# Attention with one output bank for both halves of the queries, and the copy of the second half moved ahead of two masks

### What does this kernel compute?

```python
# x: 2 x 1024 x 512, 32 query heads, 8 key/value heads, head size 16
scores = jnp.einsum('bqhd,bkhd->bhqk', xq, xk) / math.sqrt(HEAD_DIM)
scores = jnp.where(causal[None, None], scores, -jnp.inf)
probs = jax.nn.softmax(scores.astype(jnp.float32), axis=-1).astype(xq.dtype)
out = jnp.einsum('bhqk,bkhd->bqhd', probs, xv).reshape(b, s, N_HEADS * HEAD_DIM)
return out @ Wo
...
x = _layernorm(x + _L0_attn_ref(x, Wq, Wk, Wv, Wo), axis=-1)
x = _layernorm(x + _L0_ffn_ref(x, ...), axis=-1)      # mixture of 16 experts, top 2, and a shared one
```

### What was edited?

The tile out_ps has 512 columns in place of 1024, so both halves accumulate into the same bank. The first matmul of half 1 waits until half 0 of the same group has been copied; the first matmul of half 0 waits until half 1 of the group before has been copied. VectorE's copy of half 1 stands before the masks of beat 1 of the next group and no longer before those of beat 2. The copy of half 0 stays where it was, behind the first two divisions in an odd group.

```diff
@@ -591,7 +591,8 @@
     wo_raw, = overlay(nc, place["wo_lo"], ("wo_raw", [P, KC, DIM], F32))
     with ExitStack() as until_built:
         ring = [until_built.enter_context(nc.psum_tensor(f"ring{j}", [P, SEQ], F32)) for j in range(3)]
-        out_ps = until_built.enter_context(nc.psum_tensor("out_ps", [P, SEQ], F32))
+
+        out_ps = until_built.enter_context(nc.psum_tensor("out_ps", [P, CHUNK], F32))
     loaded = [sem("loaded0"), sem("loaded1")]
     LOADS, STAGES = 12, 2 * REP
     wo_in, gate_in, gate_made, wo_made, a_made = [sem(n) for n in ("wo_in", "gate_in", "gate_made", "wo_made", "a_made")]
@@ -775,7 +776,7 @@
 
                 dve.wait_ge(staged[(g - 2) % 4], ((g - 2) // 4 + 1) * STAGES * DMA)
             cols = slice(half * CHUNK, (half + 1) * CHUNK)
-            nc.vector.tensor_copy(o_t[g % 2][:, cols], out_ps[:, cols]).then_inc(out_copied, 1)
+            nc.vector.tensor_copy(o_t[g % 2][:, cols], out_ps[:]).then_inc(out_copied, 1)
 
         def invert(pair):
 
@@ -804,7 +805,7 @@
         dve.wait_ge(cap_made, 2)
         for g in range(GROUPS + 1):
             for beat in range(NB if g < GROUPS else 0):
-                if g >= 1 and beat == 2:
+                if g >= 1 and beat == 1:
                     copy_out(g - 1, 1)
                 for i, (kt, half, j) in enumerate(units_of(beat)):
                     if diagonal(kt, half):
@@ -838,6 +839,7 @@
 
         def weigh(g, kt, half):
             a, b = span(kt, half)
+            start = half * CHUNK
             if diagonal(kt, half):
 
                 pe.wait_ge(masked, g * MASKS + masks_until(kt, half))
@@ -845,11 +847,11 @@
                 if half == 0:
 
                     pe.wait_ge(v_staged, g + 1)
-                if g >= 1:
-
-                    pe.wait_ge(out_copied, 2 * g - 1 + half)
+                if g >= 1 or half == 1:
+
+                    pe.wait_ge(out_copied, 2 * g + half)
             for h in range(REP):
-                last = nc.tensor.matmul(out_ps[VW * h:VW * (h + 1), a:b], v_st[g % 2][:, kt, :],
+                last = nc.tensor.matmul(out_ps[VW * h:VW * (h + 1), a - start:b - start], v_st[g % 2][:, kt, :],
                                         prob_of(kt)[:, h, a - first_of(kt):b - first_of(kt)], start=kt == 0, stop=(kt + 1) * P == (half + 1) * CHUNK)
             last.then_inc(weighed, 1)
```

### What did one profiled run look like?

The page is one execution under the profiler, slowest core; times in us unless marked ns, Lnnn a source line. Parts: engine busy times, 40 slices in busy tenths (PEclk is TensorE's granted clock), DMA queues, the critical chain, the costliest instruction groups (busy, mean ns, idle before and its releaser), DMA issues.

```text
span 751.8 us, 12188 instructions
## 1 busy us (share of the span) xinstructions
PE 703.4 (94%) x4348; PEld 440.5 (59%) x4348; DVE 420.6 (56%) x762; ACT 435.3 (58%) x593; POOL 172.7 (23%) x170
## 2 busy tenths in 40 slices
PE   4999949999999999999979999998999999999993
PEld 3666723333333333333358888887777777778882
DVE  2678885555646464654647643582333333444996
ACT  3444449999999999999926543111222222331245
POOL 0435015000000000000007402134333332206881
PEclk9999959999999999999999999999999999999997
DMA  8144777466657575755384225109955555424674
GB/s 309 60 137 148 188 210 209 85 98 106 108 88 121 103 122 84 138 101 93 101 249 132 85 83 170 41 1 329 378 167 164 166 169 158 151 85 116 169 236 165
DMA packets 58284, 109.46 MB, mean 146 GB/s; under 512 B 11568, under 2 KB 23472, under 8 KB 58224
## 3 DMA queue, kind: packets, MB, share of 16 engines
q1 hardware_dynamic: 40864, 70.90, 38.2%
q0 software_dynamic: 6320, 20.71, 9.7%
q10 hardware_dynamic: 11040, 17.04, 6.3%
HBM read 72.19 MB, written 31.98 MB: 139 GB/s over the span
## 4 chain that ended last, share of the span: by engine, by line
PE 56%; issue 12%; ACT 9%; DVE 7%; DMA 7%; POOL 6%; SPq 2%; ACTq 0%; DVEq 0%; POOLq 0%
PE out_ps L852 12%; PE ring L835 10%; PE bank L1670 10%; ACT prob L727 6%; PE bank L1541 5%; PE bank L1501 5%; PE bank L1680 5%; POOL y_g L1085 4%; PE bank L1586 3%; PE bank L1651 2%; DVE prod L263 2%; DMA w<-in_w_qkv 2%; DMA q_st<-m_scratch 2%; DVE rot L272 1%; DVE prob L815 1%
## 5 line engine op out<-in xcount | busy, mean ns | idle before, releaser
L727 ACT ACTIVATE prob<-ring 128x1024 f32<-128x1024 f32 (+1 forms) x320 | 266.6, 1028 | 3.6 <-PE ring L835 3.6
L852 PE MATMUL out_ps<-prob,v_st 128*32 128x512 f32 (+3 forms) x1536 | 158.6, 500 | 2.4 <-DVE prob L815 1.2
L835 PEld LDWEIGHTS ring<-q_st,k_st 64*128 64x128 f32 x768 | 66.5, 187 | 135.2 <-ACT prob L727 91.9
L835 PE MATMUL ring<-q_st,k_st 64*128 64x512 f32 (+3 forms) x768 | 131.1, 412 | 7.5 <-DMA q_st<-m_scratch 3.8
L815 DVE TENSOR_TENSOR prob<-prob,cap 128x256 f32<-128x256 f32 (+1 forms) x192 | 99.9, 539 | 67.5 <-ACT prob L727 65.9
L1670 PE MATMUL bank<-w_all,x_t 128*128 x376 | 91.6, 386 | 0.1
L1670 PEld LDWEIGHTS bank<-w_all,x_t 128*128 128x128 f32 x376 | 67.7, 190 | 9.2 <-issue 0.3
L1232 ACT ACTIVATE gate<-bank 128x128 f32<-128x128 f32 x47 | 13.0, 277 | 102.0 <-PE bank L1670 102.0
L1079 POOL DMA_INDIRECT x_g<-x_scratch,table x47 | 44.5, 946 | 97.3 <-PE bank L1651 95.6
L852 PEld LDWEIGHTS out_ps<-prob,v_st 128*32 128x32 f32 x1536 | 33.6, 108 | 42.5 <-issue 28.9
L1430 DVE TENSOR_TENSOR acts<-bank,gate 128x128 f32<-128x128 f32 x47 | 13.7, 292 | 77.6 <-ACT gate L1232 77.6
(11 more groups left out here) (218 smaller groups left out, 1116.4 us busy)
## 6 DMA issues: line engine op xcount, KB each, us to landing
y_scratch<-y ACTq DMA_DIRECT2D x47, 256.0 KB, 2.5
q_scratch<-parts SPq DMA_DIRECT2D x32, 256.0 KB, 3.3
q_st<-q_scratch SPq DMA_DIRECT2D x32, 256.0 KB
w_all<-in_w_gate_up SPq DMA_DIRECT2D x16, 512.0 KB, 8.9
k_st<-k_scratch SPq DMA_DIRECT2D x96, 64.0 KB
q_st<-q_scratch SPq DMA_DIRECT2D x32, 128.0 KB
rows<-in_x SPq DMA_DIRECT2D x4, 1024.0 KB, 9.1
o_c<-o_t SPq DMA_DIRECT2D x64, 64.0 KB, 3.9
```

The costliest lines, as they stand in the source:

```text
L727: nc.scalar.activation(prob_view(kt, j, a, b), score_view(ring[n % 3], kt, half, j), ACT.Exp, scale=SCALE).then_inc(expd, 1)
L835: last = nc.tensor.matmul(view[:, 2 * z + jj if j is None else z, :], k_st[parity][rows, kt * P:(kt + 1) * P], q_st[parity][rows, jj, a:b] ...
L852: last = nc.tensor.matmul(out_ps[VW * h:VW * (h + 1), a:b], v_st[g % 2][:, kt, :], prob_of(kt)[:, h, a - first_of(kt):b - first_of(kt)], s ...
```

### What were the times without the change?

| what | value |
|---|---|
| time, median of 3 | 752.13 us |
| the profiled execution's own time | 753.53 us |
| its span | 751.8 us |
| TensorE (PE) matmul busy | 703.4 us |
| ScalarE (ACT) busy | 435.3 us |
| VectorE (DVE) busy | 420.6 us |
| first and last copy of out_ps start | 116.5 and 378.8 us |

### What happened to the run time?

Slower: a run takes 0.83% more time than it did.

The changed kernel took 758.53 us, the median of 8 runs (756.54 to 762.71), against 752.25 us for the kernel before (8 runs, 751.18 to 754.15): a ratio of 1.0083, with a 95% interval of 1.0068 to 1.0098. It is slower by 6.3 us, outside the predicted range, and its times spread wider.

The account below looks back on a forecast made before the run. ScalarE's exponentials, busy 266.6 us, were taken to set the time. Remaining lateness of 3.0 + 0.7 us, less slack of 0.7 us in the worst group and 0.3 in the others, gave 2.7 us: 754.8 us, range 752.2 to 757.6.

Parts of the forecast that it names:

- ScalarE sets the time, and TensorE's lateness costs only beyond a slack of about 0.7 us: In attention: ScalarE's exponentials bound; delays cost only ScalarE's wait, with estimated slack 0.7 us in worst group, 0.3 in others.
- the step that charged small latenesses of 0.3 to 0.4 us: Copy of half 0 in two odd groups: 0.3 to 0.4 us of lateness remains in each, 0.7 together before slack.
- The earlier copy gives back 0.9 us of each lateness: Odd groups: the earlier second-half copy starts stores and inverse sooner, taking an estimated 0.9 us off each lateness.
- 0.3 was forecast: Group 5, copy of half 0 behind divisions: 1.2 us late, less 0.9 us given back by the earlier copy.
- 3.0 was forecast: Worst odd group, copy of half 0 behind divisions: 3.8 us late, 3.0 us remaining after the earlier copy's gain.
- A stall costs itself once: Odd groups: TensorE has little room to catch up, so ScalarE pays most of the remaining 3.0 + 0.7 us, less slack.
- The change of groups is free: Next group's start: second-half copy, some 1.3 us earlier ahead of masks, holds TensorE by under 0.1 us; no term in sum.

### Why was the prediction wrong?

It forecast a slowdown of 2.7 us, to 754.8 us (752.2 to 757.6); the kernel came to 758.53 us. The direction and one mechanism held; two terms were missed and one was mis-sized.

**The main cause.** One bank lets TensorE go from one half to the next only after VectorE has copied it, and VectorE's program holds that copy behind work that is late. One part is the copy of half 0, which in odd groups stands behind two divisions that wait for a DMA: 4.2 of the 7.5 us in the profile after. With the earlier copy of half 1, both banks kept and this wait alone put in, the kernel took 759.06 us; with neither wait, 752.05. With one bank and the copy ahead of the divisions it took 755.98, and with GpSimd's splitting of the output weights also moved to later groups, 752.12 with the copy ahead of the divisions and 756.68 with it behind. (That move also takes away 1.3 us that the kernel before lost at the start of group 1.) The other part is the wait at the change of groups, of half 0 on the copy of half 1 of the group before, which alone gave 755.61 us. Alone the first part is the larger (7.0 us against 3.6), but taking it out of the changed kernel saved only 2.6 us and left 4.0 over the kernel before (752.01 beside it); why the parts do not add up is open. The stalls differ from run to run in their length and in the clock behind them.

**ScalarE sets the time, and TensorE's lateness costs only beyond a slack of about 0.7 us: right.** In group 11 the copy started 6.91 us after the one before it (301.34 to 308.25) where a group without divisions shows 4.87; it was 2.04 us late and the group 1.40 us longer. In group 7 a copy 0.63 us late cost nothing. With GpSimd's work moved and the clock at 1.00, copies 0.82, 2.04 and 2.20 us late cost 0.18, 1.41 and 1.56, which is 0.6 us of slack each time. This slack is that of the copy of half 0. So the step that charged small latenesses of 0.3 to 0.4 us was wrong too: they are free. (The forecast's sum comes to 2.7 us only if its 0.3 us of slack is taken off once for those two groups together; taken off for each it is 2.4.)

**The earlier copy gives back 0.9 us of each lateness: wrong.** The prediction let the stores start with the copy. SyncE issues in order, and its queue was the limit for the store of half 1. Its waits for a copy before it could issue a store, first before, then after:

```profile
SPq L705 <- DVE o_t L778: 22.4, 11, 8.8
```

```profile
SPq L657 <- PE ring L836: 46.0, 10, 9.3
SPq L706 <- DVE o_t L779: 6.0, 1, 6.0
```

After, the copy is nearly always done and SyncE comes late, behind its loads of queries and keys, which wait for TensorE in their turn. With the copy alone moved, a result ready at 179.72 us was sent at 181.24. The reciprocal did come 0.64 us sooner in its group: 8.21 us behind the copy of half 1 after (181.46 to 189.67), and before 7.49 us behind the old copy (180.97 to 188.46), which stood 1.36 us later. That was lost again, as the spread of the inverse took longer: from the reciprocal to the division that waited for it, 12.62 us before (188.46 to 201.08) and 13.96 after (189.67 to 203.63). Group 5 was late by 1.90 us where 0.3 was forecast; with the copy alone moved and no new wait its copy was 2.00 us late as well. Group 11, where 3.0 was forecast, was late by 2.04: its DMA came better than before, but not in time.

**A stall costs itself once: wrong.** TensorE's idle 1.81 us in group 5 was followed by a granted clock of 0.50 from 206 to 209 us, which is the lower of its two levels, 1.2 instead of 2.4 GHz. Eight matmuls took 1.90 us instead of 1.06, and the group grew by 2.80 us where group 11, as late but at a full clock, grew by 1.40. The same happened at the start of group 1: idle for 1.82 us, then a clock of 0.50 from 131 to 134 us and eight matmuls in 1.93 us. The Trainium skill, TensorE: Matmul & The Clock Gate, section "HAM oscillation — how this bites in real kernels", describes waits for DMA that send TensorE back to the slow level so that the next work starts cold; the trace agrees here, with 0.50 behind this wait for a copy that stood behind a DMA, and does not in group 11, where the clock stayed at 1.00 behind 1.97 us.

**The change of groups is free: wrong, the largest miss of a step.** The prediction saw that the next group would be held by under 0.1 us and gave it no term; it cost 3.3 us of the profile's 7.5. From the end of the copy to the first matmul pass 0.15 us (218.41 to 218.56), and TensorE has next to no slack there, so each group costs 0.10 us, 16.73 instead of 16.63: 1.5 us in 15 changes. At group 1 it costs 1.8 us more, the lower clock included. There VectorE was late with masks that took up to 1.77 us; from 150 us on the longest took 0.69 and the median 0.43:

```profile
L816 DVE TENSOR_TENSOR prob<-prob,cap x14: 409/682/1771, 109.9 to 130.7; 128x256 f32<-128x256 f32 x10, 128x512 f32<-128x512 f32 x4
```

The row gives the shortest, median and longest in ns, from 110 to 131 us after. The longest ended at 128.05, 0.54 us behind a subtraction of GpSimd that had begun before it:

```profile
125.90 1.61 POOL L762 TENSOR_TENSOR wo_lo<-wo_raw,wo_hi 128x512 fp32r<-128x512 f32 x1
126.28 1.77 DVE L816 TENSOR_TENSOR prob<-prob,cap 128x512 f32<-128x512 f32 x1
```

With GpSimd's splitting of weights moved to later groups the longest was 0.69 us and TensorE no longer waited for a copy there. The Trainium skill, SBUF — State Buffer, section "SBUF: two separate sides", says that a VectorE instruction with two inputs in SBUF and a GpSimd instruction that reads SBUF lock each other out of a shared pair of ports for a whole instruction; by that rule a mask can wait out a GpSimd instruction of 1.3 to 1.6 us, and the trace agrees, as in the two rows above.

### What carries over to other kernels?

Before a buffer is made single, list what stands ahead of its release in the releasing engine's program, and look up the slowest instance of each in the trace, the first iterations included: two divisions behind a DMA and masks slowed by another engine made this one late, not the copy's 0.69 us. A release belongs ahead of any work that waits for a DMA: here that move took off 2.6 us with GpSimd's work left in place and 4.6 us with it moved. A producer that finishes sooner starts its store sooner only if the issuing queue is free then, and where there is next to no slack even the 0.15 us from the copy's end to the next matmul is paid at every turn, here as 0.10 us a group.

### What did the runs show that was not expected?

- An idle TensorE of about 1.8 us was followed, in several places, by a granted clock of 0.50: after idle stretches of 1.81 and 1.82 us in the changed kernel and 1.83 us with only the wait at the change of groups put in. But the idle 1.97 us in its group 11 was followed by full clock (1.00 from 309 to 313 us, eight matmuls in 1.06 us), and so were 2.12 and 1.96 us with GpSimd's work moved. With only the wait of half 1 on two banks, 2.22 us in the same group was followed by 0.50 and 1.93 us. So the idle time alone does not decide it, and what else does is open. A lateness of 2.0 to 2.3 us cost the group 1.4 us in one run and 3.1 in another (19.76 less 16.63).
- The times of the changed kernel spread over 6.2 us in 8 runs (756.54 to 762.71), those of the kernel before over 3.0 (751.18 to 754.15) and, in 17 other runs, over 3.9. The spread is as wide as the loss, and fits a cost set by when a DMA lands; no run holds that landing fixed, so this is argued and not shown.
- The costs were not additive: one wait alone on two banks cost 7.0 us and the other 3.6, both together 6.3.
